# The gate of the convolved tiles in one visit of ScalarE instead of two

## The chip, the cores and the metric

The kernel runs on one core of a Trainium2 chip. Its time is device time in microseconds (us) of that core; less is better. A core has TensorE (PE, matmuls), VectorE (DVE), ScalarE (ACT), GpSimd (POOL) and SyncE (SP), which here issues the DMAs. Each engine works through its own list of instructions in order, and semaphores tie the lists together.

## The reference, cut to what matters

A network of four layers on x of 8 x 1024 x 256 in fp32: graph attention, a mixture of experts, a graph convolution, and a state-space block ("mamba"), each added to its input. The change lies in the last. There, with 1024 inner channels and 16 states:

```python
xz = jnp.einsum('bld,ed->ble', x, W_in)
u, z = jnp.split(xz, 2, axis=-1)
u_pad = jnp.pad(u, ((0, 0), (D_CONV - 1, 0), (0, 0)))
u = sum((u_pad[:, k:k + u.shape[1], :] * conv_w[:, k] for k in range(D_CONV))) + conv_b
u = jax.nn.silu(u)
dbc = jnp.einsum('bld,ed->ble', u, W_xproj)
...
delta = jax.nn.softplus(jnp.einsum('blr,dr->bld', dt, W_dt) + b_dt)
...
h = dA * h + (d_t * u_t)[..., None] * B_t[:, None, :]
y_t = jnp.einsum('bds,bs->bd', h, C_t)
...
y = y * jax.nn.silu(z)
```

The Silu of u is the gate of the convolved tiles.

## The kernel before

The last block is `mamba_phase`. It walks over 16 chunks of 512 positions (NCH = 16, F = 512), two for each row of the batch; they are counted from 0, and chunk 10 is an even one, chunks 9 and 11 are odd ones. A chunk has two halves (g = 0 and 1) of four channel tiles of 128 channels, and a half has 64 units (m = 0 to 63): 2 pairs of tiles x 16 states x 2 tiles. A unit is one scan of VectorE over 128 x 512 (L2139). For each unit ScalarE makes the decay dA (L1976, or L1979 into PSUM for three of the 16 states) and products X (L1944), TensorE turns X into the scan's input (`fill`, L1575 and L1577), VectorE scans, GpSimd multiplies the state by C (L1847), and TensorE adds that to y (`add_up`, L1594). For the three states of PS GpSimd makes the scan's input itself (L1839).

The rings between the engines are short. There are 4 buffers of dA (RA), 4 of PSUM for scan inputs (RB), 8 of h (RH) and 4 of hC (RC). So dA of unit m waits for the scan of unit m - 4, `fill` of unit m too, and GpSimd's product of unit m waits for the addition of unit m - 4.

Between the units stands, written out by hand, all that prepares the next half or chunk. The tables at L1353 to L1376 say at which unit m of which half an engine takes which step. What matters here:

- U_PE, U_ACT, U_DVE: the projection of u for the next chunk by TensorE (L1558), ScalarE's copy of it (`copy_u`, L1901), and VectorE's three taps of the convolution (`conv`, L2078), for the eight tiles n = 0 to 7 in the order U_ORDER.
- HEAD_DVE: VectorE adds the taps that reach back into the chunk before, for two tiles at a time (`heads`, L2090), in the first half at units 33 and 55, in the second at 9 and 22.
- SILU_U: ScalarE's Silu of the convolved tiles (`silu_u`, L1906). It waits for the heads of its tile.
- X_PE = 26: from unit 26 of the second half TensorE takes one x product a unit (L1616), eight in all. The first waits until all eight tiles have had their Silu (`s_u`).
- Z_PE, Z_ACT: the projection of z and ScalarE's copy (L2007). SILU_Z: its Silu (L1910) at unit 59 of the first and 49 of the second half. GATE_DVE: VectorE's product with it (L2117), for the first two tiles of the half after the scans of units 57 and 58.
- DE_DVE and DU_DVE: VectorE's step size (L2106) and step input (L2112) for the next half.

ScalarE's functions come from tables. dA needs Exp, the gate needs Silu, and the compiler puts a table load where a function's table isn't there. So each visit to Silu has a load in front and one behind it, at the next Exp.

Of the kernel before, what the change touches and what calls it, by code (L numbers as in the profile page):

```python
# [1303 lines left out]
def mamba_phase(nc, life, keep, xn4T_d, x3_d, conv_w, conv_b, W_xprojT, W_dtT, b_dt, A_log, D, b_fc2, out, L):  # L1304
# [49 lines left out]
    U_ACT = ({13: 0, 25: 1, 44: 2, 51: 3}, {3: 4, 7: 5, 16: 6, 22: 7})  # L1354
    U_DVE = ({14: 0, 25: 1, 42: 2, 53: 3}, {1: 4, 5: 5, 19: 6, 20: 7})
    HEAD_DVE = ({33: 0, 55: 1}, {9: 2, 22: 3})
    SILU_U = ({46: (0, 1)}, {24: (2, 3, 4, 5, 6, 7)})
    X_PE, X_ACT = 26, 35
    B_PE, B_ACT, B_DVE = 36, 38, 37
    HEAD_POOL = 42  # L1360
# [30 lines left out]
    with ExitStack() as ctx:  # L1391
# [491 lines left out]
        def _(act):  # L1883
# [19 lines left out]
            def silu_u(c, hf, n):  # L1903
                j = U_ORDER[n]
                act.wait_ge(s_hd, c * (KD // 2) + n // 2 + 1)
                S(u[:, u_of(j, hf), :], u[:, u_of(j, hf), :], ACT.Silu, bias=cb[:, j:j + 1]).then_inc(s_u, 1)  # L1906
# [51 lines left out]
            def chunk(c, bt, hf, first, last):  # L1958
                for g in range(2):
                    H = c * 2 + g  # L1960
                    start, end = first and g == 0, last and g == 1
                    for m in range(NM):
# [64 lines left out]
                        if not last:  # L2027
                            for n in SILU_U[g].get(m, ()):
                                silu_u(c + 1, 1 - hf, n)
# [161 lines left out]
def network(nc, consts, x, adj, adjT, gnn_W, gnn_a, gnn_beta, gate_wT, gate_b, w1, b1T, w2, b2, weight, bias,  # L2191
# [14 lines left out]
    with ExitStack() as life, ExitStack() as whole:  # L2206
        m = Place(nc, whole, life, "fused")
        fused = (m.sb("wf", [P, KC, E2]), m.sb("buz", [P, E2 // P]), m.sb("wc", [P, DI // P, C]))
        with ExitStack() as ctx:
            m = Place(nc, ctx, life, "keep")  # L2210
            gidx = m.sb("gidx", [P, 2, NT], I32)
            wk = m.sb("wk", [P, 2, NT])
            dinv = m.sb("dinv", [P, N // P])
            with ExitStack() as tables:
                m = Place(nc, tables, life, "tab")
                lg = m.sb("lg", [P, NT, E])
                cst = m.sb("cst", list(consts.shape))
                table = m.sb("table", [P, E * SLOTS // P], I32)
                with ExitStack() as first:
                    used = attention_phase(nc, first, dinv, x, adj, gnn_W, gnn_a, gnn_beta, gate_wT, gate_b, x1_d, xn2_d, lg, consts, cst)  # L2220
                    clear(nc, used)
                weights = ExpertWeights(nc, Place(nc, tables, life, "ew"), w1, b1T, w2, b2)
                routing_phase(nc, life, (gidx, wk), cst, lg, table, y_d, CAP, SLOTS, fused, (W_inT, W_fc1, b_fc1, W_out, W_fc2T), weights)
                experts_phase(nc, life, xn2_d, table, weights, y_d, CAP)
            graph_phase(nc, life, (gidx, wk), dinv, x1_d, y_d, adjT, weight, bias, x3_d, xn4T_d)
        mamba_phase(nc, life, fused, xn4T_d, x3_d, conv_w, conv_b, W_xprojT, W_dtT, b_dt, A_log, D, b_fc2, out, N)
# [48 lines left out]
```

## Time and profile before

| | us |
|---|---|
| median of 3 runs | 5464.29 |
| lowest and highest | 5464.2, 5484.58 |
| the profiled execution | 5481.89 |
| its span | 5480.0 |

The profiled execution has 99852 instructions. The scans of `mamba_phase` run from 1843 to 5454 us of the span. The whole span's busy time is 87% on PE, 71% on DVE, 70% on ACT and 64% on POOL. In 40 equal slices, tenths of each slice:

```profile
PE   7888689998788789898898988988889888898987
DVE  7777531011554689888888888888888788888887
ACT  4555032221112798898898899888889889888896
POOL 1112021100552488888798898987889889798898
```

The last 26 slices are the scan phase, in which four engines are busy eight or nine tenths. A row of a timeline gives the start in us from the span's beginning, the length in us, the engine, line, operation and tiles, and how many instructions were merged; in brackets behind it stands how long the engine had been idle and what ended that.

### The profile page before, as it was taken

The page shows a single profiled execution, that of the slowest core. Times are in us where ns is not written, and L with a number is a line of the kernel's source. Part 1 is how long each engine was busy: PE and PEld are TensorE (multiplying, and loading weights), DVE is VectorE, ACT ScalarE, POOL GpSimd, SP SyncE. Part 2 cuts the span into 40 slices and gives each one's busy share as a digit, 9 for nine tenths or more (in the row PEclk, how much of TensorE's full clock was granted, in tenths as well). Part 3 has the DMA queues.
Part 4 walks back from the last instruction along what each step waited for, and adds up shares of the span by engine and source line. Part 5 has one row for each costly group of instructions (what it writes and reads, how often), then busy time and mean ns, then how long its engine had stood idle before and what let it go on. Part 6 is the DMA issues. An engine that isn't in the chain of part 4 may idle for free. (4 is left out here: it accounts for less than half of the span.)

```text
span 5480.0 us, 99852 instructions
## 1 busy us (share of the span) xinstructions
PE 4749.5 (87%) x28132; PEld 3779.1 (69%) x28132; DVE 3895.5 (71%) x5271; ACT 3816.2 (70%) x7601; POOL 3515.0 (64%) x3015
## 2 busy tenths in 40 slices
PE   7888689998788789898898988988889888898987
PEld 5777467776676467667676676766767667676676
DVE  7777531011554689888888888888888788888887
ACT  4555032221112798898898899888889889888896
POOL 1112021100552488888798898987889889798898
PEclk9999769999899899999999999999999999999999
DMA  2111222221543122223232232322323223232232
GB/s 69 49 46 51 103 35 64 67 59 53 126 113 78 57 78 91 88 78 94 75 92 88 80 94 78 94 92 72 94 78 94 87 76 96 72 93 89 79 94 76
DMA packets 284947, 437.19 MB, mean 80 GB/s; under 512 B 36413, under 2 KB 130493, under 8 KB 283741
## 3 DMA queue, kind: packets, MB, share of 16 engines
q1 hardware_dynamic: 274397, 403.43, 24.2%
q0 software_dynamic: 9984, 27.28, 3.0%
q8 instruction: 225, 3.69, 0.3%
q14 instruction: 341, 2.79, 0.2%
HBM read 377.12 MB, written 53.48 MB: 79 GB/s over the span
## 5 line engine op out<-in xcount | busy, mean ns | idle before, releaser
L1847 POOL TENSOR_TENSOR mb_hC<-mb_h,mb_C 128x512 f32<-128x512 f32 x2048 | 2625.1, 1313 | 484.9 <-PE mb_ps_y L1594 450.6
L1976 ACT ACTIVATE mb_dA<-mb_delta,mb_A 128x512 f32<-128x512 f32 x1664 | 1175.9, 715 | 111.2 <-DVE mb_h L2139 107.5
L1594 PE MATMUL mb_ps_y<-mb_ident,mb_hC 128*128 128x128 f32 x8192 | 1239.8, 279 | 13.9 <-POOL mb_hC L1847 13.3
L1944 ACT ACTIVATE mb_X<-mb_duT,mb_Bt 128x256 f32<-128x256 f32 x2496 | 1161.7, 499 | 0.1
L1575 PE MATMUL mb_ps_d<-mb_ident,mb_X 128*128 128x128 f32 x4992 | 878.6, 287 | 294.6 <-DVE mb_h L2139 252.0
L1575 PEld LDWEIGHTS mb_ps_d<-mb_ident,mb_X 128*128 128x128 f32 x4992 | 614.7, 145 | 723.5 <-DVE mb_h L2139 454.6
L2139 DVE TENSOR_TENSOR_SCAN mb_h<-mb_dA,mb_hl,mb_ps_d 128x512 f32<-128x512 f32 x832 | 1021.7, 1264 | 95.4 <-PE mb_ps_d L1577 57.6
L2139 DVE TENSOR_TENSOR_SCAN mb_h<-mb_dA,mb_ps_d 128x512 f32<-128x512 f32 x832 | 974.5, 1204 | 117.6 <-PE mb_ps_d L1577 92.3
L1594 PEld LDWEIGHTS mb_ps_y<-mb_ident,mb_hC 128*128 128x128 f32 x8192 | 991.2, 145 | 54.9 <-issue 24.8
L1577 PE MATMUL mb_ps_d<-mb_diagB,mb_duT 128*128 128x128 f32 x3328 | 667.5, 284 | 0.0
L1577 PEld LDWEIGHTS mb_ps_d<-mb_diagB,mb_duT 128*128 128x128 f32 x3328 | 527.2, 200 | 0.0
L1839 POOL TENSOR_TENSOR mb_dBu<-mb_du,mb_B 128x512 f32<-128x512 f32 x384 | 492.7, 1291 | 44.4 <-DVE mb_du L2112 37.9
L1016 ACT ACTIVATE ex_hT<-ex_ps,ex_b1c 128x307 f32<-128x307 f32 x256 | 132.3, 517 | 406.9 <-PE ex_ps L976 406.9
L1558 PE MATMUL mb_ps_a<-mb_xT,fused_wf 128*128 128x512 f32 x632 | 340.2, 622 | 52.1 <-DVE mb_u L2078 38.6
L951 POOL DMA_INDIRECT ex_xg<-xn_dram,tab_table x80 | 75.9, 948 | 476.3 <-PE ex_ps_tp L966 264.8
L2139 DVE TENSOR_TENSOR_SCAN mb_h<-mb_ps_d,mb_hl,mb_dBu 128x512 f32<-128x512 f32 x192 | 239.2, 1266 | 79.8 <-POOL mb_dBu L1839 39.1
L222 POOL TENSOR_SCALAR att_ve<-att_mv 128x1 f32<-128x1 f32 x64 | 37.7, 590 | 390.4 <-DVE att_mv L470 390.4
L1640 PE MATMUL mb_ps_b<-fused_wc,mb_z 128*128 128x256 f32 x1024 | 285.8, 385 | 1.6 <-DVE mb_o L2122 0.9
L1979 ACT ACTIVATE mb_ps_d<-mb_delta,mb_A 128x512 f32<-128x512 f32 x384 | 262.6, 684 | 28.5 <-DVE mb_h L2139 27.1
L2139 DVE TENSOR_TENSOR_SCAN mb_h<-mb_ps_d,mb_dBu 128x512 f32<-128x512 f32 x192 | 228.9, 1207 | 73.4 <-ACT mb_ps_d L1979 50.0
L986 PE MATMUL ex_ps<-ew_w,ex_hT 128*128 128x256 f32 (+1 forms) x1280 | 278.2, 380 | 0.6 <-ACT ex_hT L1016 0.6
L1214 PE MATMUL gr_ps_o<-gr_sup,gr_aT 128*128 128x256 f32 x1024 | 247.8, 398 | 32.2 <-DVE gr_x L1281 32.2
(252 smaller groups left out, 7286.9 us busy)
## 6 DMA issues: line engine op xcount, KB each, us to landing
mb_C<-mb_BC_dram SPq DMA_DIRECT2D x1024, 256.0 KB, 3.2
ew_w<-in_L_ffn_w_dram SPq DMA_DIRECT2D x16, 1024.0 KB, 7.9
mb_B<-mb_BC_dram SPq DMA_DIRECT2D x48, 256.0 KB, 3.6
y_dram<-ex_o SPq DMA_DIRECT2D x72, 128.0 KB, 1.7
att_x<-in_x_dram SPq DMA_DIRECT2D x8, 1024.0 KB, 5.7
x_dram<-att_x SPq DMA_DIRECT2D x64, 128.0 KB, 1.7
xn_dram<-att_xn SPq DMA_DIRECT2D x64, 128.0 KB, 1.8
gr_x<-x_dram SPq DMA_DIRECT2D x8, 1024.0 KB, 7.9
```

What stands on the lines that cost most here:

```text
L986: last = nc.tensor.matmul(ps2[0:n, r % 2, 0:C], hT[:, j, r * P:r * P + n], w2s[:, q, j, :], start=(j == 0), stop=(j == KH - 1))
L1558: return T_.matmul(bank[:, :], wf[:, k, n * P:n * P + P], xT[:, slot, k, :], start=(k == 0), stop=(k == KC - 1))
L1575: T_.transpose(ps_d[:, m % RB, q * P:q * P + P], X[:, (g * 2 * NZ + z_state(p, s)) % RX, q, i * P:i * P + P], ident[:, :])
L1577: last = T_.matmul(ps_d[:, m % RB, q * P:q * P + P], duT[:, turned(g, p), q, i * P:i * P + P], diagB[:, hf, q - NA, ZS.index(s), :], start ...
L1594: last = T_.matmul(ps_y[:, i, q * P:q * P + P], hC[:, m % RC, q * P:q * P + P], ident[:, :], is_transpose=True, start=False, stop=(s == NS ...
L1640: last = T_.matmul(ps_b[:, t * C:t * C + C], z[:, k, (2 * s + t) * P:(2 * s + t) * P + P], wc[:, k, :], start=(k == 0), stop=(k == KD - 1))
L1839: G(dBu[:, n % RP, :], du[:, p * NT + i, :], Bb[:, PS.index(s), :], ALU.mult).then_inc(s_bu, 1)
L1847: G(hC[:, m % RC, :], h[:, m % RH, :], Cb[:, s % NC, :], ALU.mult).then_inc(s_hc, 1)
L1944: S(X[:, (g * 2 * NZ + n) % RX, q, :], duT[:, turned(g, p), q, :], ACT.Copy, scale=Bt[:, hf, q, s:s + 1]).then_inc(s_xa, 1)
L1976: S(dA[:, m % RA, :], delta[:, g * NI + t, :], ACT.Exp, scale=A[:, g * NI + t, s:s + 1]).then_inc(s_da, 1)
L1979: S(ps_d[:, m % RB, :], delta[:, g * NI + t, :], ACT.Exp, scale=A[:, g * NI + t, s:s + 1]).then_inc(s_da, 1)
L2139: V.tensor_tensor_scan(out=h[:, m % RH, :], data0=dA[:, m % RA, :] if s in ZS else ps_d[:, m % RB, :], data1=ps_d[:, m % RB, :] if s in ZS ...
```

## The change

The first half's entry of SILU_U is emptied, and the second half's visit at unit 24 gets all eight tiles. `silu_u(c + 1, 1 - hf, n)` for n = 0 and 1 no longer follows unit 46 of the first half. Nothing else is changed.

```diff
@@ -1354,7 +1354,7 @@
     U_ACT = ({13: 0, 25: 1, 44: 2, 51: 3}, {3: 4, 7: 5, 16: 6, 22: 7})
     U_DVE = ({14: 0, 25: 1, 42: 2, 53: 3}, {1: 4, 5: 5, 19: 6, 20: 7})
     HEAD_DVE = ({33: 0, 55: 1}, {9: 2, 22: 3})
-    SILU_U = ({46: (0, 1)}, {24: (2, 3, 4, 5, 6, 7)})
+    SILU_U = ({}, {24: (0, 1, 2, 3, 4, 5, 6, 7)})
     X_PE, X_ACT = 26, 35
     B_PE, B_ACT, B_DVE = 36, 38, 37
     HEAD_POOL = 42
```

## Rows read from the trace of the kernel before

**Rows 1.** Busy us (instructions) in a window: PE, PEld, DVE, ACT, POOL, clock, DMA, GB/s

```profile
3900.00:4700.00 800.00, 710.73 (x4696) 562.79 (x4695) 683.17 (x660) 713.72 (x1415) 694.01 (x557) 0.96 0.29 86
```

**Rows 2.** Waits over the whole span: who waited for whom, us, times, longest

```profile
POOL mb_hC L1847 <- PE mb_ps_y L1594: 450.6, 319, 6.8
ACT mb_dA L1976 <- DVE mb_h L2139: 107.5, 111, 3.7
```

**Rows 3.** Timeline of ACT, chunk 10, first half, unit 46

```profile
4188.18 0.68 ACT L2007 ACTIVATE mb_z<-mb_ps_b,fused_buz 128x512 f32<-128x512 f32 x1
4188.88 1.28 ACT L1906 ACT_TABLE_LOAD   x1
4190.17 1.34 ACT L1906 ACTIVATE mb_u<-mb_u,mb_cb 128x512 f32<-128x512 f32 x2
4191.53 1.28 ACT L1979 ACT_TABLE_LOAD   x1
4192.82 0.69 ACT L1979 ACTIVATE mb_ps_d<-mb_delta,mb_A 128x512 f32<-128x512 f32 x1
```

**Rows 4.** The tiles' Silu: loads, its idle time before, who waited for it

```profile
L1906 ACT ACT_TABLE_LOAD  x31: 1283/1283/1283, 1795.1 to 5174.3; - x31
...
  DVE mb_u L2090: 12.0, 15
...
  PE mb_ps_b L1616: 11.9, 7
```

**Rows 5.** Timeline of PE, chunk 10, first half, unit 52

```profile
4201.95 1.12 PE L1558 MATMUL mb_ps_b<-mb_xT,fused_wf 128*128 128x512 f32 x2 [1.78 <-ACT mb_z L2007]
```

**Rows 6.** Timeline of DVE: unit 53 of chunks 0 and 14; units 55, 57 of chunk 10

```profile
1929.66 1.22 DVE L2139 TENSOR_TENSOR_SCAN mb_h<-mb_dA,mb_ps_d 128x512 f32<-128x512 f32 x1 [1.03 <-PE mb_ps_d L1577]
...
5120.70 1.22 DVE L2139 TENSOR_TENSOR_SCAN mb_h<-mb_dA,mb_ps_d 128x512 f32<-128x512 f32 x1 [0.29 <-PE mb_ps_d L1577]
...
4207.47 1.21 DVE L2139 TENSOR_TENSOR_SCAN mb_h<-mb_dA,mb_ps_d 128x512 f32<-128x512 f32 x1
...
4213.62 0.69 DVE L2117 TENSOR_TENSOR mb_z<-mb_ps_a,mb_z 128x512 f32<-128x512 f32 x1 [0.93 <-ACT mb_z L1910]
```

**Rows 7.** Timeline of DVE, chunk 11, first half, units 54, 55 and 57

```profile
4432.92 1.28 DVE L2139 TENSOR_TENSOR_SCAN mb_h<-mb_dA,mb_hl,mb_ps_d 128x512 f32<-128x512 f32 x1 [0.28 <-issue]
...
4434.76 1.27 DVE L2139 TENSOR_TENSOR_SCAN mb_h<-mb_dA,mb_hl,mb_ps_d 128x512 f32<-128x512 f32 x1
...
4440.33 0.69 DVE L2117 TENSOR_TENSOR mb_z<-mb_ps_a,mb_z 128x512 f32<-128x512 f32 x1 [0.60 <-ACT mb_z L1910]
```

**Rows 8.** The gate multiplication (L2117): one releaser of its idle time, us, times

```profile
  ACT mb_z L1910: 14.6, 16
```

**Rows 9.** Timeline of ACT, first half, dA of unit 59 in chunks 10 and 11

```profile
4209.65 0.72 ACT L1976 ACTIVATE mb_dA<-mb_delta,mb_A 128x512 f32<-128x512 f32 x1
...
4436.36 0.71 ACT L1976 ACTIVATE mb_dA<-mb_delta,mb_A 128x512 f32<-128x512 f32 x1
```

**Rows 10.** Timeline of ACT, chunk 10, second half, unit 12

```profile
4239.96 0.72 ACT L1976 ACTIVATE mb_dA<-mb_delta,mb_A 128x512 f32<-128x512 f32 x1 [1.54 <-DVE mb_h L2139]
```

**Rows 11.** Timeline of ACT, chunk 10, second half, visit at unit 24

```profile
4261.81 1.34 ACT L1906 ACTIVATE mb_u<-mb_u,mb_cb 128x512 f32<-128x512 f32 x2 [0.56 <-DVE mb_u L2090]
```

**Rows 12.** The same in chunk 9

```profile
4037.59 1.33 ACT L1906 ACTIVATE mb_u<-mb_u,mb_cb 128x512 f32<-128x512 f32 x2 [1.02 <-DVE mb_u L2090]
```

**Rows 13.** Timeline of PE, second half, first x product of chunks 9 and 10

```profile
4040.08 1.07 PE L1616 MATMUL mb_ps_b<-mb_u,mb_xp 128*64 128x512 f32 x2
...
4263.29 1.04 PE L1616 MATMUL mb_ps_b<-mb_u,mb_xp 128*64 128x512 f32 x2 [1.15 <-ACT mb_u L1906]
```

**Rows 14.** Timeline of DVE, step input of unit 59, chunks 10 and 11

```profile
4217.06 1.30 DVE L2112 TENSOR_TENSOR mb_du<-mb_delta,mb_u 128x512 f32<-128x512 f32 x1
...
4443.90 5.07 DVE L2112 TENSOR_TENSOR mb_du<-mb_delta,mb_u 128x512 f32<-128x512 f32 x1
```

**Rows 15.** Timeline of POOL beside the second of these

```profile
4442.23 6.18 POOL L1847 TENSOR_TENSOR mb_hC<-mb_h,mb_C 128x512 f32<-128x512 f32 x5
```

**Rows 16.** The heads (L2090): ns min/median/max

```profile
L2090 DVE TENSOR_TENSOR mb_u<-mb_u,mb_head x64: 142/694/3598, 1781.6 to 5177.6; 128x6 f32<-128x6 f32 x64
```

## The prediction

> **What bounds the kernel now.** I read the busy time of a stretch of the scan phase first [rows 1], then the waits [rows 2], then the timelines of single stretches. The reader is to see that no engine binds everywhere. In 800 us of the steady part TensorE and ScalarE are busy 89%, GpSimd 87%, VectorE 85% [rows 1]. So the worth of a ScalarE microsecond depends on where in the chunk it is saved. The waits say the same: GpSimd waits longest, for TensorE's additions, and ScalarE waits 107.5 us for VectorE's scans [rows 2], because its ring of four dA tiles lets it run four units ahead and no further.
>
> **What is removed in the first half.** There the visit at unit 46 takes from 4188.88 to 4192.82 us, 3.94 us: a table load, two Silu of 1.34 us together, a table load back [rows 3]. The line's own row counts 31 loads [rows 4]: one in the prologue, two in each of the 15 chunks that prepare a next one. The change removes 15 visits, 59 us of ScalarE, of which 30 loads of 1.283 us (one in and one back for each) are 38 us that don't come back elsewhere. The Trainium skill, "ScalarE: Activation LUTs", section "What ACT_TABLE_LOAD costs", adds a drain of about 1.38 us to every switch. By that the 30 loads would be worth 80 us, but rows 3 show the load 0.02 us behind the instruction ahead of it and the Silu 0.01 us behind the load, so the sum has no drain.
>
> What does the visit hold up? I take VectorE's timeline as the measure, since from unit 38 of the first half into the second its scans and its own other work follow one another nearly without idle time. Three of its waits behind the visit are ScalarE's doing:
> - TensorE's Z product at unit 52 waits 1.78 us for ScalarE's copy of z [rows 5], and VectorE's scan of unit 53 then waits for TensorE. This stands in the eight even chunks, 1.03 us in the first and 0.29 us in the last of them [rows 6], 0.62 us in the mean: 5 us. It goes whole, as ScalarE gets up to 3.9 us earlier.
> - In the odd chunks VectorE idles 0.28 us ahead of unit 54 [rows 7], seven times: 2 us. The trace names no releaser. I take it for the same lateness of TensorE; its lower bound is nothing.
> - The multiplication with the gate of z waits for ScalarE's Silu of z at unit 59: 0.93 us in an even chunk, 0.60 in an odd one [rows 6, 7], 14.6 us over all 16 [rows 8]. ScalarE can't come as early as it likes: dA of unit 59 needs the scan of unit 55. In the even chunk that scan ended at 4208.68 (4207.47 + 1.21) and dA began at 4209.65, so up to 0.97 us can be won and the whole wait goes. In the odd chunk the scan ended at 4436.03 and dA began at 4436.36, so 0.33 of the 0.60 can be won [rows 6, 7, 9]. That makes 8 x 0.92 + 7 x 0.3 = 9.4 us.
>
> The gain is 5 + 2 + 9.4 = 16.4 us on VectorE's path. The rest of the 59 us turns into ScalarE waiting for scans, as it does even now in the second half, 1.54 us at unit 12 [rows 10], so that no earliness reaches the second visit. Bounds: 9 us (the last item alone) and 59 us (every microsecond counts).
>
> **What is added in the second half.** Two Silu, 1.34 us by the removed pair [rows 3], join six at unit 24. They run ahead of the pair for tiles 6 and 7, and that pair already waits for VectorE's addition of the heads: 0.56 us in an even chunk, 1.02 us in an odd one [rows 11, 12], 12.0 us in 15 visits [rows 4]. The wait swallows its length of the 1.34 us, so the visit grows by 0.78 or 0.32 us. Behind it on ScalarE stands dA of unit 25, and VectorE waits for that; on TensorE the eight x products wait, which need all eight tiles. TensorE is the full engine from here to about unit 34, and VectorE waits for it there, so TensorE's delay lasts and ScalarE's is covered by it. In the even chunk TensorE waited 1.15 us for the last Silu [rows 13] and would wait 0.78 us more. In the odd chunk the last Silu ended at 4038.92 (4037.59 + 1.33) and the x product began at 4040.08 [rows 12, 13], 1.16 us later, so 0.32 us more costs nothing there. The line has 7 waits of TensorE, one of them in the prologue [rows 4], so not every chunk has one. I take 0.7 us in the seven chunks with the short wait for the heads and 0.1 us in the eight with the long one: 5.7 us. Bounds: nothing, if other work covers all of it, and 15 x 1.34 = 20 us, if no wait swallows anything.
>
> No DMA moves and no queue of SP or GpSimd is passed. The counter of finished tiles has one waiter, the x product, and nobody reads tiles 0 and 1 between the old place and the new one.
>
> **A cost that is not the change's own.** VectorE's operations with both inputs in SBUF stretch when GpSimd runs. The step input of unit 59 takes 1.30 us in one chunk and 5.07 us in another, while GpSimd passes with five products in 6.18 us [rows 14, 15]. Six of the 16 chunks have the 5 us form. After five of them the addition of the heads at unit 9, a small tile with a median well under 1 us, takes up to 3.6 us [rows 16]. I price a lost race at 3.7 + 2.6 = 6.3 us, some 35 us for the profiled run. Both forms begin equally deep in a GpSimd instruction, about 0.5 us after its start, so it looks like a race that is lost now and then. The change moves both engines here by 1 to 2 us and can alter the odds. The Trainium skill, "SBUF — State Buffer", where it explains its diagram, calls the port pair that VectorE and GpSimd share an exclusive lock, held for a whole instruction. By that the stretch would be one GpSimd instruction, about 1.28 us, at most: the 1.30 us form fits it, the 5 us form does not.
>
> **The sum.** The profiled run took 5481.89 us: 5481.89 - 16.4 + 5.7 = 5471.2, a gain of 11 us. The median shown is 5464.29, or 17.6 us less, about half of the profiled run's lost races. I keep the gain and put it to the median: 5464 - 11 = 5453 us.
>
> **Rivals.**
> - ScalarE is the bound. Its unbroken run after the visit speaks for it. All 59 us come back, less 15 x 0.54 for the longer second visit: 5464 - 51 = 5413. The scan waits of rows 10 and the limit by the scan of unit 55 speak against it.
> - The new phase spares VectorE the lost races. The median run has some 17 us of them left: 5453 - 17 = 5436.
> - Slower: the new phase loses the race of unit 59 in most chunks, say 12 of 16, six more than the profiled run: 5471 + 6 x 6.3 = 5509. Two further lost races already eat the gain, which is the point from which it decides. For it speaks that GpSimd is packed there [rows 15], against it that the place in its instruction need not be the same.
> - Nothing is won ahead, and the second visit holds TensorE by the whole 1.34 us: 5464 + 20 = 5484. Against it stands the wait for the heads [rows 11, 12].
> - The change doesn't do what it says, the loads turn up at another function: 5464.
>
> **How the numbers follow.** Forecast 0.49, ScalarE the bound 0.10, races spared 0.17, races lost in most chunks 0.11, longer second visit 0.09, no effect 0.04. About 0.5% (27 us) is what a measurement of this kernel can tell from no change. Under 5437 lie the first rival, 0.10 of the second and 0.03 of the forecast: 0.23. Above 5492 lie 0.09 of the third and 0.02 of the fourth: 0.11. The other 0.66 is within. The range from 5420 to 5492 leaves out the first rival and most of the third, which is no more than 2 in 10, and holds the bounds of both costs short of ScalarE being the bound.
>
> **What would show it.** Right: 16 loads at the line of the tiles' Silu instead of 31; one visit a chunk with eight Silu, in which the wait for the heads is near 0; no wait of the Z product at unit 52; the wait of the gate multiplication down from 14.6 to about 5 us; more idle time of ScalarE ahead of dA; TensorE waiting some 6 us more ahead of the x products. Wrong: a gain of over 3 us in each chunk, or a first x product that comes over 1 us later in each. The number of 5 us step inputs at unit 59 says whether the races moved.

## The result, and the profile after

The changed kernel takes 5441.59 us in the median of 7 runs (5427.04 to 5459.06), beside 5481.68 us for the kernel before in 7 runs (5464.2 to 5508.0). The ratio is 0.9938, 95% interval 0.9914 to 0.9962: faster by 0.62%, 34 us. Taken again later, on one chip with other kernels, the change gave 5439.34 us (12 runs) beside 5469.44 (23 runs), ratio 0.9954, interval 0.9933 to 0.9974: 25 us. The medians alone lie 40 and 30 us apart; the ratios and their intervals are taken as the measure. The time lies inside the forecast range, 11 us under the forecast of 5453. The gain is two to three times the 11 us that the prediction worked out, at or beyond the 0.5% within which it put it (0.62% and 0.46%). That the time is nearer than the gain is luck: the forecast started from 5464.29, the median of three runs, and seven runs have their median at 5481.68, 17 us higher.

The profiled run took 5442.34 us. The first lines of the page, span and busy time of each engine:

```profile
span 5440.5 us, 99822 instructions
...
PE 4743.4 (87%) x28132; PEld 3771.0 (69%) x28132; DVE 3880.1 (71%) x5271; ACT 3776.2 (69%) x7571; POOL 3514.3 (65%) x3015
```

Thirty instructions are gone, all table loads of ScalarE: its busy time fell from 3816.2 to 3776.2 us, and 30 x 1.283 is 38.5 of these 40. VectorE, which the change does not touch, is busy 15.4 us less (3895.5 before). Its instructions are the same 5271, so they were stretched less.

The same 800 us window as [rows 1], busy us and instructions of PE, PEld, DVE, ACT and POOL, then clock, DMA share and GB/s:

```profile
3900.00:4700.00 800.00, 714.77 (x4702) 562.33 (x4700) 684.21 (x667) 710.62 (x1423) 698.00 (x559) 0.96 0.27 86
```

ScalarE now does eight more instructions in the window at slightly less busy time; GpSimd and TensorE are a little fuller. No engine became the bound.

The waits that answer to [rows 2], over the whole span (us, times, longest):

```profile
POOL mb_hC L1847 <- PE mb_ps_y L1594: 427.0, 324, 6.8
...
ACT mb_dA L1976 <- DVE mb_h L2139: 113.0, 129, 3.7
```

ScalarE waits for VectorE's scans 113.0 us instead of 107.5: only 5.5 of the 59 us that left the first half went there.

The line of the tiles' Silu, answering to [rows 4]; the first heading of waits (its own idle time) now has nothing under it, and the second says who waited for it:

```profile
L1906 ACT ACT_TABLE_LOAD  x16: 1283/1283/1283, 1783.6 to 5138.0; - x16
its engine sat idle before it (us, times) until:
who waited for it (us, times):
  PE mb_ps_b L1616: 8.4, 5
```

Sixteen loads instead of 31, no wait for the heads instead of 12.0 us, and TensorE's x products wait 8.4 us in 5 places instead of 11.9 in 7; 7.3 us of both stand in the prologue, so that in the chunks TensorE waits less than before. The visit of chunk 10 on ScalarE's timeline, second half, unit 24:

```profile
4232.81 1.28 ACT L1906 ACT_TABLE_LOAD   x1
4234.10 5.01 ACT L1906 ACTIVATE mb_u<-mb_u,mb_cb 128x512 f32<-128x512 f32 x8
4239.14 1.28 ACT L1979 ACT_TABLE_LOAD   x1
```

Eight Silu without a gap, and neither a load nor a Silu is more than 0.03 us behind the instruction ahead of it. The Trainium skill, "ScalarE: Activation LUTs", section "What ACT_TABLE_LOAD costs", adds a drain of about 1.38 us to a switch. It is seen in neither kernel: in both the load and what follows it start within 0.03 us.

Now the first half, where the visit was removed at unit 46. In the same chunk, ScalarE's next copy of z, two units behind the place where the visit stood:

```profile
4166.53 0.69 ACT L2007 ACTIVATE mb_z<-mb_ps_b,fused_buz 128x512 f32<-128x512 f32 x1 [2.74 <-PE mb_ps_b L1558]
```

This wait is new. The view of line L2007 shows its idle time and who waited for it, after:

```profile
  PE mb_ps_b L1558: 34.9, 16
...
  PEld mb_ps_b L1558: 4.7, 16
```

Before, ScalarE waited there once, for 0.7 us, and TensorE waited 21.2 us (and its weight loads 25.2) for ScalarE. The two have changed places: the Z product no longer waits for the copy of z, and the copy of z waits for the Z product. (TensorE's weight loads still wait 4.7 us for it.) Of the 59 us taken off ScalarE, 34.2 stand in this one wait: 2.7 us in chunks 0, 4, 6 and 10, 2.2 us in chunks 2, 8, 12 and 14, and 2.05 us in the seven odd ones that prepare a next chunk. So ScalarE came out of it 1.2, 1.7 or 1.9 us earlier, not 3.94.

The multiplication with the gate (line L2117), idle time of VectorE until ScalarE's Silu of z was done, answering to [rows 8], and the first of these multiplications in chunks 10 and 11 on VectorE's timeline, answering to [rows 6, 7]:

```profile
  ACT mb_z L1910: 10.6, 9
```

```profile
4184.81 0.69 DVE L2117 TENSOR_TENSOR mb_z<-mb_ps_a,mb_z 128x512 f32<-128x512 f32 x1 [0.92 <-ACT mb_z L1910]
...
4414.29 0.67 DVE L2117 TENSOR_TENSOR mb_z<-mb_ps_a,mb_z 128x512 f32<-128x512 f32 x1
```

The wait fell by 4.0 us, not by 9.4: the odd chunks lost all of their 0.60, the even ones kept their 0.92. But a wait is the difference of two arrivals, and VectorE's own arrival moved as well. Chunk 8 of the changed kernel, the scan of unit 55, the heads, and the multiplication:

```profile
3730.29 1.20 DVE L2139 TENSOR_TENSOR_SCAN mb_h<-mb_dA,mb_ps_d 128x512 f32<-128x512 f32 x1
...
3732.18 0.38 DVE L2090 TENSOR_TENSOR mb_u<-mb_u,mb_head 128x6 f32<-128x6 f32 x1
...
3735.85 0.69 DVE L2117 TENSOR_TENSOR mb_z<-mb_ps_a,mb_z 128x512 f32<-128x512 f32 x1 [1.00 <-ACT mb_z L1910]
```

The wait is still 1.00 us, yet the multiplication begins 4.35 us behind the end of scan 55, where it began 4.95 us behind it before: the heads take 0.38 us instead of 1.12, and VectorE waits the sooner. Measured like this, from the end of scan 55 to the start of the multiplication, chunks 2, 8, 12 and 14 gain 0.6 us each, chunks 0, 4, 6 and 10 nothing, and the odd chunks 0.2 to 0.3 us each (4.3 before, 4.03 to 4.08 after), not 0.60, as their heads now take 1.1 us instead of 0.65. Units 56 to 58 take 93.3 us instead of 97.5 in sum, 4.2 less.

### Where the time went, by stretches

To add up such pieces I took the ends of VectorE's 2048 scans from each trace, cut each chunk at fixed units, and summed each stretch over chunks 0 to 14. In the kernel before these are 347.2 us (first half, units 46 to 58), 115.5 (60 to 63), 247.8 (second half, 0 to 8), 345.2 (10 to 23) and 354.5 (24 to 35), of 3413.3 in all. The difference of each trace to that first one, us; the last column also has the stretches that are not shown, which agree within about 3 us in sum:

```
                        46-58   60-63  2nd 0-8  10-23   24-35   total
after                   -16.3     3.2    -0.8   -11.5     3.6   -24.1
after, once more        -15.3    -7.6    -1.7    -9.0     2.3   -32.7
before, once more        -0.6     3.9     1.1     7.3    -1.0     7.7
e1_first_dropped        -17.4    -4.2    -0.9    -9.9    -1.2   -34.6
e2_second_longer          0.1    -3.7    -0.0     0.4     3.2    -0.2
e3_no_switch            -16.3    -0.6     1.9     3.2    -0.8   -14.0
e4_behind_heads         -15.4     3.4     0.7    -1.9    20.4     7.6
e5_before_psum            2.5     8.1    -5.3   -14.8     2.7    -7.9
e6_after_psum           -15.3    -2.0    -2.6   -17.0     4.6   -31.9
e7_after_later_inputs   -17.4    16.6    -4.0   -17.2     3.2   -20.8
e8_before_later_inputs   -0.6    31.9    -2.3   -17.4     0.3     9.8
e9_input_at_56          -13.1   -26.5    -1.6   -17.3     3.1   -58.5
e10_inputs_55_56         14.6   -47.2     2.8   -14.3     2.5   -38.6
```

The profiled runs differ by 39.5 us in their spans: 24.1 in the chunks of the table, 3.5 in the last chunk (its step input of unit 59 took 1.74 us instead of 5.44), and 11.9 ahead of the first scan, where both kernels are the same and all traces scatter between 1821 and 1843 us. The first column is the change's own. It repeats: every kernel without the first visit, or without its loads, has -15.3 to -17.4 where no step input was moved into it. Even its spread is explained. The gain of 0.6 us that chunk 8 shows above comes in three even chunks in the kernels with -15.3 and -15.4, in four in those with -16.3, and in five in those with -17.4, and in none without the change: a chunk of that kind is worth some 1.0 us in units 46 to 58. The fifth column has 2.3 to 4.6 in every kernel with a longer second visit ahead of the heads, but also 2.7 in e5, which has none, so that it is less sure. The three between them move by up to 11 us from run to run of one kernel.

### The profile page after: what moved, and what is told of

It reads as the page before. It is cut to its first block, busy times and chain, and to the rows that moved or that the text cites. A ratio compares the mean times of both kernels' runs of the same rounds, so it can differ in the third digit from the quotient of the medians.

```text
span 5440.5 us, 99822 instructions
## 1 busy us (share of the span) xinstructions
PE 4743.4 (87%) x28132; PEld 3771.0 (69%) x28132; DVE 3880.1 (71%) x5271; ACT 3776.2 (69%) x7571; POOL 3514.3 (65%) x3015
## 3 DMA queue, kind: packets, MB, share of 16 engines
q1 hardware_dynamic: 274397, 403.43, 23.6%
## 4 chain that ended last, share of the span: by engine, by line
PE 31%; ACT 22%; issue 6%; DVE 4%; POOL 1%; ACTq 0%; DVEq 0%; POOLq 0%
PE mb_ps_y L1594 7%; ACT mb_X L1944 6%; PE mb_ps_d L1575 6%; ACT mb_dA L1976 5%; PE mb_ps_a L1558 4%; PE mb_ps_d L1577 3%; DVE mb_h L2139 3%; PE mb_ps_b L1640 2%; PE mb_ps_b L1616 2%; PE mb_ps_b L1558 2%; ACT mb_ps_d L1979 2%; PE mb_ps_y L1589 1%; ACT mb_z L1910 1%; DVE mb_u L2078 1%; ACT L1976 1%
## 5 line engine op out<-in xcount | busy, mean ns | idle before, releaser
L1976 ACT ACTIVATE mb_dA<-mb_delta,mb_A 128x512 f32<-128x512 f32 x1664 | 1175.8, 716 | 116.1 <-DVE mb_h L2139 113.0
L976 PE MATMUL ex_ps<-ex_xgT,ew_w 128*128 128x307 f32 x1024 | 268.7, 424 | 0.5 <-DVE ex_xgT L1028 0.5
```

Source lines behind the costliest of these rows:

```text
L1976: S(dA[:, m % RA, :], delta[:, g * NI + t, :], ACT.Exp, scale=A[:, g * NI + t, s:s + 1]).then_inc(s_da, 1)
```

## The experiments

### The parts by themselves

**e1_first_dropped**: the first visit is gone and nothing is added to the second.

```
-    SILU_U = ({}, {24: (0, 1, 2, 3, 4, 5, 6, 7)})
+    SILU_U = ({}, {24: (2, 3, 4, 5, 6, 7)})
...
-                pe.wait_ge(s_u, c * KD + KD)
+                pe.wait_ge(s_u, c * (KD - 2) + KD)
```

> The first visit is dropped and its two Silu are not made up for later (tiles 0 and 1 stay without their gate), so this is the gain of the change alone. My theory, that VectorE's path sets the time: the stretch of units 46 to 59 of the first half is 16 us shorter in sum over 15 chunks than in the kernel before, as in the changed kernel, and the second half costs nothing, so it is only some 4 us below the changed kernel: about 30 us under before with the luck of the lost races, 20 without. Rival, ScalarE is the bound: the 15 x 3.94 = 59 us all come back, another 19 us below the changed kernel. Rival, the measured gain is the races' luck alone: no more than 5 us under before.

Measured: 5437.95 us (10 runs) beside 5475.8 (31 runs of the kernel before, for this and the next three), ratio 0.9927, interval 0.9898 to 0.9957. By stretches -17.4 in the first column, -1.2 in the fifth. Removing the visit altogether gives 38 us in the medians, and the whole change 40 and 30 in its two comparisons: what the second visit's longer stay costs is too small for the medians, and by the fifth column it is 4 to 5 us.

**e2_second_longer**: the kernel before, and in the second visit two Silu more, ahead of the six.

```
+                            for n in (0, 1) if g == 1 and m in SILU_U[g] else ():
+                                k = u_of(U_ORDER[n], 1 - hf)
+                                S(u[:, k, :], u[:, k, :], ACT.Silu, bias=cb[:, n:n + 1])
```

> The first visit stays as before, and the second one makes the Silu of tiles 0 and 1 once more ahead of the other six (they get their gate twice), so this is the cost of the change alone. My theory: the wait for the heads swallows most of 1.24 us, TensorE starts its x products 3 to 6 us later in sum, units 24 to 36 of the second half are 4 us longer, and the total is 3 to 6 us over before, within noise. Rival, the second visit holds everything up by its full length: 19 us over before. Rival, ScalarE is the bound: also 19 us.

Measured: 5474.49 us (10 runs), ratio 1.0003, interval 0.9971 to 1.0035. By stretches +3.2 at units 24 to 35, and -3.7 at units 60 to 63, which the races below account for. So the cost term of the forecast, 5.7 us, was of the right size, and rather 3: 3.2 here, 3.6 and 2.3 in the two traces of the change.

**e3_no_switch**: the kernel before with its first visit kept, but with a function that needs no table load in place of the Silu: 1.34 us of work stay there, 2.57 us of loads go.

```
-                S(u[:, u_of(j, hf), :], ..., ACT.Silu, ...).then_inc(s_u, 1)
+                S(u[:, u_of(j, hf), :], ..., ACT.Identity if early else ACT.Silu, ...).then_inc(s_u, 1)
```

> As the kernel before, but the first visit applies Identity instead of Silu (tiles 0 and 1 stay without their gate), which needs no table, so the two loads of 1.283 us go and the two operations of 1.34 us stay. My theory: the 2.57 us are enough to end the waits of TensorE at unit 52 and of the gate, which are limited by VectorE's scans, so nearly the whole 16 us of units 46 to 59 comes back: 13 to 16 us there, and nothing is added in the second half. Rival, each microsecond of ScalarE counts alike: 65% of the 16 us, 10 to 11 us there, or 38 us if ScalarE is the bound.

Measured: 5435.87 us (10 runs), ratio 0.993, interval 0.9897 to 0.9962, and the wait of the gate multiplication 10.6 us in 9 places, as in the changed kernel. Units 46 to 58 gain 16.3 us, the changed kernel's number to the tenth. The loads alone bring everything that the visit can give: the remaining 1.34 us are worth nothing here, since ScalarE would only wait longer for the Z product. That wait is 21.3 us here and 34.9 in the changed kernel.

**e4_behind_heads**: the changed kernel with the two added Silu behind the pair that waits for the heads, not ahead of it.

```
-    SILU_U = ({}, {24: (0, 1, 2, 3, 4, 5, 6, 7)})
+    SILU_U = ({}, {24: (2, 3, 4, 5, 6, 7, 0, 1)})
```

> As the changed kernel, but in the second visit tiles 0 and 1 come last, behind the pair that waits for VectorE's addition of the heads. My theory: the wait for the heads (0.56 and 1.02 us) returns and hides nothing, the last Silu ends 0.6 to 1.0 us later than in the changed kernel, the x products of TensorE and with them everything behind start later by that, 10 to 14 us over the changed kernel in sum, nearly all of it in units 24 to 36 of the second half. Rival, TensorE and VectorE have room there: no difference from the changed kernel.

Measured: 5462.63 us (10 runs), ratio 0.997, interval 0.9937 to 1.0003. By stretches 20.4 us in the fifth column, 17 more than in the changed kernel. ScalarE's timeline of chunk 10:

```profile
4246.24 2.56 ACT L1906 ACTIVATE mb_u<-mb_u,mb_cb 128x512 f32<-128x512 f32 x4
4249.36 2.56 ACT L1906 ACTIVATE mb_u<-mb_u,mb_cb 128x512 f32<-128x512 f32 x4 [0.56 <-DVE mb_u L2090]
```

The wait for the heads is back, 0.56 us, the same as in [rows 11], and two Silu more stand behind it. TensorE's timeline of the same place:

```profile
4252.07 1.94 PE L1616 MATMUL mb_ps_b<-mb_u,mb_xp 128*64 128x512 f32 x2 [2.38 <-ACT mb_u L1906]
...
4255.78 1.07 PE L1616 MATMUL mb_ps_b<-mb_u,mb_xp 128*64 128x512 f32 x2
```

and two windows, columns as above (the granted clock, as a share of the full one, is the third number from the right):

```profile
4251.00:4256.00 5.00, 3.93 (x12) 2.16 (x13) 2.06 (x3) 4.97 (x10) 1.98 (x2) 0.66 0.15 52
4256.00:4261.00 5.00, 5.00 (x25) 2.48 (x24) 4.35 (x4) 5.00 (x13) 3.25 (x3) 1.00 0.16 56
```

TensorE had waited 2.43 us for VectorE until 4246.49 and then these 2.38 us. The granted clock was 1.00 until 4252 and 0.50 from 4253 to 4255, its levels of 2.4 and 1.2 GHz, which makes the mean of 0.66: the first pair of x products took 1.94 us, the pair at full clock 1.07. Five of the 15 chunks are so, with waits of 2.3 to 2.4 us and a first pair of 1.8 to 1.9 us. In the other ten TensorE waited at most 1.8 us and the pair took 1.04 to 1.21. In chunks 6, 10, 12 and 14 units 24 to 35 take 26.1 to 26.2 us, in chunks 2, 4 and 8, with full clock for the pair, 24.5, in the kernel before all seven take 23.3 to 23.6. So the longer wait costs more than its own length, and e4 came out above the 10 to 14 us that were expected. This is the cover that the prediction named, tested by taking it away: the same two Silu cost 3 us ahead of the wait and 20 behind it.

### The races

What is left, some 10 us or more, must lie in the columns between. VectorE's step input at unit 59 and the addition of the heads at unit 9 of the second half stretch there. I call it a lost race when GpSimd passes the operation with several instructions. All sizes of line L2112 (step inputs) and L2090 (heads) in the changed kernel, ns min/median/max:

```profile
L2112 DVE TENSOR_TENSOR mb_du<-mb_delta,mb_u x128: 655/691/5011, 1821.1 to 5319.3; 128x512 f32<-128x512 f32 x128
```

```profile
L2090 DVE TENSOR_TENSOR mb_u<-mb_u,mb_head x64: 144/784/3272, 1770.2 to 5141.3; 128x6 f32<-128x6 f32 x64
```

I counted, in chunks 0 to 14 of each trace, the step inputs of unit 59 over 4 us, and how many were followed by heads over 3 us:

```
before, before once more, e2:      5 + 6 + 4 = 15 of 45 lost, 15 followed
after, after once more, e1, e4:    7 + 4 + 5 + 7 = 23 of 60 lost, 9 followed
e3:                                6 of 15 lost, 6 followed
```

A lost race is as frequent after the change (38%) as before (33%). Its sequel is rarer: 5 in a trace before, 2.25 after. The table's column of units 10 to 23, which begins right behind the heads, follows the number of long heads whatever the kernel. With 5, 6 and 4 it has 0, 7.3 and 0.4 us (before, once more, e2), with 6 and 4 it has 3.2 and -1.9 (e3, e4), with 2 and 2 it has -9.0 and -9.9 (the change once more, e1), with 1 it has -11.5 (the change) and -14.3 (e10), and with none -14.8 to -17.4 (e5 to e9). That is some 3.6 us for each. By it the rarer sequel gives 2.75 x 3.6 = 10 us. The long step input costs 3.6 to 3.7 us in units 60 to 63, before and after, beside a chunk of the same parity without one, and 4.2 us up to unit 23 of the second half. One thing more is the change's own: the step input of unit 59 in odd chunks takes 0.86 instead of 1.38 us in its short form and 4.54 instead of 5.07 in its long one. An odd chunk without a long form is 0.36 us shorter for it from the end of scan 59 to that of scan 23 of the second half, 2.5 us in seven chunks. Six experiments move the race itself.

**e5_before_psum** and **e6_after_psum**: the step input of unit 59 reads one operand from PSUM instead of SBUF, in the kernel before and in the changed one.

```
-                V.tensor_tensor(du[:, t, :], delta[:, j, :], u[:, u_of(j, hf), :], ALU.mult)...
+                V.tensor_tensor(du[:, t, :], delta[:, j, :], ps_a[:, :] if psum else u[...], ALU.mult)...
...
+                                step_input(..., g == 0 and m == 59)
```

> The kernel before, but the step input of unit 59 in the first half reads PSUM instead of the tile u (so this one step input is wrong), and so has only one operand in SBUF. My theory, that two SBUF operands are what loses the race against GpSimd: this step input takes 0.7 us in all chunks, the addition of the heads at unit 9 that follows has no 3 us form either, and the kernel is 30 to 40 us faster than before, with a narrower spread of its runs. Rival, the long form has nothing to do with the operands: some five of 16 chunks keep it.

> The changed kernel with the same step input out of PSUM. My theory: without the races the change is worth what its own stretches show, 16.3 us less in units 46 to 59 and 3.6 us more in units 24 to 36 of the second half, so 12 to 14 us under the kernel before with the same step input. If the races make up the rest of the 34 us measured, this difference stays at 13; the rival, that the change saves ScalarE time elsewhere too, wants 30 us or more here.

Measured: 5462.97 us for e5 (12 runs, ratio 0.999, interval 0.9973 to 1.0007) and 5446.35 for e6 (9 runs, ratio 0.9955, interval 0.9937 to 0.9973), beside 5467.33 (32 runs, for these two and the next two). The operation with the PSUM operand takes 0.66 us in all 16 chunks of both. And the race moves on. VectorE's timeline of e5, units 59 and 61 of chunk 10:

```profile
4201.00 0.66 DVE L2112 TENSOR_TENSOR mb_du<-mb_delta,mb_ps_a 128x512 f32<-128x512 f32 x1
...
4203.82 4.65 DVE L2112 TENSOR_TENSOR mb_du<-mb_delta,mb_u 128x512 f32<-128x512 f32 x1
```

The step input two units later, which takes at most 0.76 us in the kernels before and after, now takes over 2 us in 10 of 16 chunks of e5 and 7 of e6. Removing the race at one place gained next to nothing (-0.1%, where 30 to 40 us were expected), while the change's own gain stands with it as without it: 5462.97 - 5446.35 = 17 us in the medians, 17.8 in the first column (2.5 + 15.3).

**e7_after_later_inputs** and **e8_before_later_inputs**: the same two step inputs at units 61 and 62 instead of 59 and 61.

```
-    DU_DVE = ({46: 0, 48: 1, 59: 2, 61: 3}, ...)
+    DU_DVE = ({46: 0, 48: 1, 61: 2, 62: 3}, ...)
```

> A version meant to be better than both: the changed kernel with the step inputs of tiles 2 and 3 after the scans of units 61 and 62 instead of 59 and 61. At unit 61 GpSimd waits for TensorE and no lost race was seen. My theory: no 5 us form is left, the price of some six lost races at 4 to 8 us goes, 25 to 35 us under the changed kernel. Rival: the step input comes too late for TensorE's turn at unit 2 of the next half, or the race is lost at the new place as often: no gain, or up to 10 us slower.

> The kernel before with the same later step inputs and nothing else. My theory: 35 to 40 us under the kernel before, as the races cost it more (7.7 us each) than the changed kernel; the version with the change stays some 13 us ahead of it. Rival, the later places are as exposed: within 10 us of before.

Measured: 5442.43 us for e7 (12 runs, ratio 0.9948, interval 0.9928 to 0.9969), 5477.43 for e8 (12 runs, ratio 1.0006, interval 0.9988 to 1.0023). At the new place, unit 61, the step input takes over 2 us still more often, in 12 and 14 of 16 chunks. No heads at unit 9 are long in either. The change gains 35 us between e8 and e7, where 13 were expected, and with no sequel in either: 16.8 us stand in the first column and 15.3 in units 60 to 63, where e7 has two long step inputs fewer and three of 3.2 us among the rest. A rarer sequel can't be the cause there. A later place is no better than the old one.

**e9_input_at_56**: the changed kernel with the first of the two step inputs three units earlier.

```
-    DU_DVE = ({46: 0, 48: 1, 59: 2, 61: 3}, ...)
+    DU_DVE = ({46: 0, 48: 1, 56: 2, 61: 3}, ...)
```

> A version meant to be better than both: the changed kernel with the step input of tile 2 after the scan of unit 56 instead of 59, where VectorE waits up to 1 us for ScalarE's Silu of z in even chunks anyway. Theory: the gate's wait falls by the step input's 0.66 us or more, 5 us in sum, and the race moves to unit 56 or 61 with it, so 5 us under the changed kernel, or equal. Rival: the race is bound to GpSimd's run there and not to the place, and its price grows: 5 to 15 us over the changed kernel.

Measured: 5405.84 us, 6 runs between 5399.3 and 5410.06, beside 5469.44, ratio 0.9887, interval 0.9862 to 0.9913. I had expected 5 us of it; it is 34 us better than the changed kernel of the same chip. Its two lines of sizes:

```profile
L2112 DVE TENSOR_TENSOR mb_du<-mb_delta,mb_u x128: 655/684/1693, 1815.3 to 5277.4; 128x512 f32<-128x512 f32 x128
```

```profile
L2090 DVE TENSOR_TENSOR mb_u<-mb_u,mb_head x64: 138/734/1327, 1766.2 to 5101.0; 128x6 f32<-128x6 f32 x64
```

The longest step input of the run takes 1.69 us, the longest heads 1.33. No step input and no heads are lost in it, and the six runs lie within 11 us of each other, where those of the kernels told of so far spread over 25 to 61 us in 7 to 12 runs (e6 over 17, in 9 runs). The page's first lines:

```profile
span 5400.3 us, 99822 instructions
...
PE 4727.1 (88%) x28132; PEld 3757.7 (70%) x28132; DVE 3850.9 (71%) x5271; ACT 3772.5 (70%) x7571; POOL 3519.1 (65%) x3015
```

Same instructions, VectorE busy 29.2 us less than after the change alone. In the table, beside the kernel before, the gain stands at units 60 to 63 (-26.5), where the long step input had pushed the scans, and at 10 to 23 (-17.3), where the long heads had. Beside the changed kernel's first trace it is 29.7 and 5.8 us. The gate's wait fell too:

```profile
  ACT mb_z L1910: 4.9, 9
```

since the step input now fills VectorE's idle time ahead of the multiplication.

**e10_inputs_55_56**: both step inputs earlier, at 55 and 56.

```
-    DU_DVE = ({46: 0, 48: 1, 59: 2, 61: 3}, ...)
+    DU_DVE = ({46: 0, 48: 1, 55: 2, 56: 3}, ...)
```

> The same with both step inputs early, after the scans of units 55 and 56, so that VectorE has no operation with two SBUF operands between unit 57 and unit 9 of the second half. Theory: if the race is lost only behind unit 57, where the scans and gate products let GpSimd catch up, no 4 us form is left and the kernel is 20 to 30 us under the changed one. Rival: the race follows the step inputs to the new places, no gain.

Measured: 5430.56 us (6 runs), ratio 0.9931, interval 0.9904 to 0.9958. The gate's wait is down to 0.3 us and no step input takes over 1.84 us, but units 46 to 58 now carry two operations more and lose 14.6 us, against -47.2 at units 60 to 63: 32.6 gained over the two, where e9 has 39.6. The 20 to 30 us under the changed kernel that were expected came to 9. One heads addition of 3.28 us is left, and no long step input stands ahead of it, so the heads can be long without one.

Beside e9 and e10 both kernels of the change were run once more under their own names, without an edit: the kernel before gave 5469.34 us (12 runs, ratio to its fellows 0.9992, interval 0.9971 to 1.0013), the changed one the 5439.34 us above. Their traces are the second and third line of the table.

> The kernel before once more, for a second count of lost races and a second set of times. Theory: the scan phase's stretches are the same to 1 us but for those behind unit 59 of the first half, some five long step inputs in 15 chunks, each followed by a long addition of the heads and 7.7 us dearer than a chunk without. If the races were a property of that one execution, there are none or twice as many.

> The changed kernel once more. Theory: units 46 to 59 at 331 us in sum against 347, units 24 to 36 of the second half at 358 against 354; five to seven long step inputs, of 4.5 us in odd chunks, most without a long addition of the heads behind them, so 4 to 5 us a chunk; 20 to 30 us under before in total. If the change is worth its own stretches alone, 13 us.

## Why the prediction was right or wrong

**TensorE's Z product, 5 us: right in kind, wrong in its reason.** ScalarE's lateness there is gone (21.2 us of TensorE's waiting to none), and with it VectorE's wait at unit 53, to 0 or 0.3 us. But "ScalarE gets up to 3.9 us earlier" is wrong. It got 1.2 to 1.9 us earlier, because the copy of z had hidden its own dependence on the Z product behind the visit: 2.05 to 2.74 us of the 3.94 turned into waiting at once. Before the change this wait showed as 0.7 us in one place, so it could not be read off as a wait. It could have been worked out, from when the product of that copy ended.

**The odd chunks' unit 54, 2 us: right.** The 0.28 us are gone.

**The gate's wait, 9.4 us: the term of the gain that was most wrong, 4.2 measured.** It took ScalarE's earliness as given and asked only what the scan of unit 55 would allow: all of 0.92 in the even chunks, 0.3 of 0.6 in the odd. In the odd chunks that was right. dA of unit 59 starts 0.03 us behind scan 55 instead of 0.33, the whole margin of [rows 7, 9], and the multiplication comes 0.2 to 0.3 us sooner; that the trace shows all 0.60 us of the wait gone is VectorE's longer heads. The even chunks are where the step failed, 2.4 us instead of 7.4. In chunks 2, 8, 12 and 14, where ScalarE had come out of the wait for the Z product 1.7 us earlier, dA of unit 59 starts 0.38 us behind scan 55 instead of 0.97 and the multiplication comes 0.6 us sooner, though its wait stays. In chunks 4, 6 and 10, with 1.2 us, dA still starts 0.97 us behind, as in [rows 6, 9], and nothing is won. That the wait fell by 4.0 us and the time by 4.2 is an accident of these opposite parts.

**The sum of the first half, 16.4 us: measured 16.3 and 15.3, by partly other items.** VectorE's idle time in units 46 to 63, added up over the chunks, fell from 19.3 to 8.8 us, 10.5 us: 4.0 of it the gate's wait, the rest the waits at units 53 and 54 and gaps under 0.15 us. The other 6 us are instructions of VectorE that stretch less, 2.8 of them at unit 50 in three chunks, where one took 1.73 us before and 0.76 after. The agreement of the sums is luck, then: too much at the gate made up for stretching that the forecast did not look at.

**The second visit, 5.7 us: right about the cover, over by about 2, and wrong about the path.** The wait for the heads swallowed what it could, the cost stands in the even chunks as forecast (3.5 of the 3.6 us in the changed kernel's first trace), and e2 and e4 show both ends: 3 us with the cover, 20 without. The 20 agree with the forecast's upper bound of 15 x 1.34, but by another way: the granted clock adds its part in five chunks. The path was to be TensorE waiting some 6 us more ahead of the x products. It did not: it waited 8.4 us in 5 places instead of 11.9 in 7, while VectorE's scans lose 3 us there; in e2 that wait was 13.7 us in 9 places, 1.8 more than before. By what way the 3 us reach the scans is open.

**ScalarE as the bound (5413): wrong.** e1 takes the whole visit away and adds nothing, and gains 38 us, not 59, of which 17.4 stand in the stretch behind the visit; e3 shows that the last 1.34 us of each visit are worth nothing.

**The other rivals.** The races were not lost in most chunks (7 of 16 in the profiled run, 4 in chunks 0 to 14 of the second), so 5509 did not come; the second visit's 20 us needed the order of e4; and the loads did go, so "no effect" falls.

**The races: the missed term.** The prediction priced a lost race at 6.3 us, and let the change leave their sum as it is. Of its rivals "spared" (5436) came nearest in time, but what it says did not happen: the step inputs of unit 59 are lost as often as before. What became rarer is the second loss, at the heads, which followed in 15 of 15 cases before and in 9 of 23 after. The step that failed is the price as a constant: from the end of scan 59 to that of scan 23 of the second half a chunk with a long step input and long heads takes 8.2 us more than one with neither in the kernel before (54.0 to 54.1 beside 45.8 to 46.0), and one with the long step input alone 4.2 us more in the changed one (49.7 to 49.9 beside 45.5 to 45.8). With the 13 us of the first and fifth column (16.3 - 3.6) and the 2.5 us of the step input in odd chunks the 10 us make 25, the size of the second comparison and inside the first one's interval (21 to 47 us). What is over in the first comparison, 9 us, lies within that interval too.

How firm is it? That the first half gives 15 to 17 us is shown, by seven traces that agree in the first column; the 3 us of the second half are less sure. That long heads cost 3.6 us each is shown by the fourteen traces. That they are rarer after the change rests on counts in few traces, and e3 speaks against a simple story: it has the full gain in its median while in its one trace all six lost races had their sequel, and its total there is only -14.0. A trace holds one execution (that of e3 took 5454.31 us, 18 over its median), and a median over ten holds other draws. The medians of e7 and e8, 35 us apart without a single long heads addition at unit 9 in their traces, point the same way: the change gives more there than its own stretches of 13 to 16 us, and not by the sequel. Why is not shown. What e9 shows is firmer: where no race is lost the kernel is 34 us faster. So some 30 us of races were in the changed kernel, and with 5 losses and 5 sequels a trace at 8.2 us the kernel before has some 41, an estimate from the counts. No run moved the step input to unit 56 in the kernel before.

How long a stretched step input is follows GpSimd's instructions. In the fourteen traces 292 step inputs take over 1.1 us, and every one of them ends 0.54 to 0.56 us behind the end of a GpSimd instruction. In the short form at unit 59 that is the instruction under way when it started, in the long form of 4.5 to 5.4 us the third one after it, the last of its row (all 51 cases of the eight traces with unchanged step inputs).

The Trainium skill, "SBUF — State Buffer", section "SBUF: two separate sides", calls the shared port pair a lock held for a whole instruction. By that a VectorE operation could be late by the rest of one GpSimd instruction, some 1.3 us. That fits the short form of [rows 14] and the 1.69 us of e9. It does not fit the form of 4.5 to 5.1 us, which GpSimd passes with three more. On VectorE's timeline of the changed kernel, chunk 10, and GpSimd's beside it:

```profile
4188.26 5.01 DVE L2112 TENSOR_TENSOR mb_du<-mb_delta,mb_u 128x512 f32<-128x512 f32 x1
```

```profile
4186.51 6.21 POOL L1847 TENSOR_TENSOR mb_hC<-mb_h,mb_C 128x512 f32<-128x512 f32 x5
```

The step input starts in the second of the five. The row of GpSimd ends at 4192.72 and the step input at 4193.27, 0.55 us later, which is nearly its own 0.66. GpSimd then waits 4.07 us for TensorE's addition. So it looks as if the step input was let in only when GpSimd had run out of work.

**What stays open.** Why the step input at unit 59 is lost in a third of the chunks, and the ones at 56 and 61 of e9 never. The place within the GpSimd instruction does not tell it: at unit 59 the lost ones (44 in chunks 0 to 14 of the eight traces counted) begin 0.43 to 0.99 us into one, the 76 others 0.43 to 0.99 us too, and the one at 61 in e9 0.13 to 0.99 us. And why a long step input is followed by long heads always before and in 9 of 23 cases after. Neither was settled by the runs.

## What to carry to other kernels

A microsecond taken from an engine is worth what the next dependence in its order lets through. Here 3.9 us came off and 2.1 to 2.7 went straight into a wait that had been hidden behind them, so for each removed piece look for what its successor needs and when that was ready, even where the profile shows no wait. And read a gain from when the waiting instruction starts, not from the length of its wait: here one wait stayed at 1.0 us while its end came 0.6 us sooner, and another lost 0.6 us while its end came 0.25 us sooner. Work that is added ahead of an instruction that waits anyway was nearly free here (3 us in 15 visits), and behind it it cost 20 us, a part of it by TensorE's clock.

Look at the maximum in a group's durations beside its median. An operation that takes 0.66 us mostly and 5 us now and then has lost something to another engine, and moving it three units earlier gave as much (34 us) as the change that was studied. Changing it where it stands, or putting it off, only moved the loss.

## What the runs showed of the hardware that was not expected

- A VectorE operation with both inputs in SBUF can be passed by several GpSimd instructions in a row and take 4.1 to 5.5 us instead of 0.66 (2.9 to 3.2 in four cases of e6 and e7); even the 128x6 addition of the heads takes 3.2 to 3.6. All 292 stretched step inputs (over 1.1 us) end 0.54 to 0.56 us behind the end of a GpSimd instruction. With one operand in PSUM the same operation took 0.66 us in all 32 cases of e5 and e6.
- Whether it is lost depends on the place in the schedule more than on the operation: on the same line of code 12 and 14 of 16 at unit 61 in e7 and e8, none at units 56 and 61 in e9.
- The scatter of the runs may follow these losses, but this is not shown: 11 us over 6 runs without any (e9), 18 over 6 with one left (e10), 25 to 61 over 7 to 12 in the others. But e6, with 7 lost in its trace, had only 17 over 9 runs, and the time ahead of the first scan, where no kernel differs, also scatters by 21 us between the traces.
- After waits of 2.43 and 2.38 us TensorE's granted clock fell from 1.00 to 0.50 for some 3 us, and a pair of matmuls took 1.94 us instead of 1.07 (e4).
